# Attention in eight tiles: V sums normalized in PSUM, and another order of the drain and the last part

## What was changed

The copy of the V sum goes; all tiles are normalized from their bank, and the next tile's sum waits for the normalization instead of the copy. In the loop the three normalization steps stand together ahead of the chunk's maximum. The first scan has timetable step 29 instead of 30. Behind the loop, the order of GpSimd's seed and products, of the reductions, the `rows` and the `u` products on TensorE, and of one scan against the mean on DVE is changed, and the mean's products are split from `rows`.

```diff
-          ... "decay": [29, 29, 30, 30, 31], "u": [29], "scan": [30]}
+          ... "decay": [29, 29, 30, 30, 31], "u": [29], "scan": [29]}
...
                 if name == "seed_decay":
                     pool.wait_ge(s_o, TILES)
+                    pool.wait_ge(s_dt[p], 1)
+                    pool.wait_ge(s_negA, 1)
...
-            for i in range(SG[LAST]):
+            for i in range(3):
                 tail(LAST, "b_diag", i)
+            tail(LAST, "seed_decay", 0)
             tail(LAST, "dta", 0)
-            tail(LAST, "seed_decay", 0)
             tail(LAST, "seed", 0)
-            for i in range(1, 4):
-                tail(LAST, "dta", i)
+            tail(LAST, "dta", 1)
+            tail(LAST, "b_diag", 3)
+            tail(LAST, "dta", 2)
+            tail(LAST, "dta", 3)
...
-            def copy_o(t):
-                act.wait_ge(s_pv, NG * (t + 1))
-                wait(act, s_o, t)
-                act.activation(oraw[:], o_bank[:, 0:RW], ACT.Copy).then_inc(s_oraw, 1)
...
-                    if t >= 2 and c == 1:
-                        copy_o(t - 2)
...
             def normalize_o(t, k):
-                o = oraw if t < TILES - 2 else o_of(t)
+                o = o_of(t)
                 if k == 0:
-                    if t < TILES - 2:
-                        dve.wait_ge(s_oraw, t + 1)
-                    else:
-                        dve.wait_ge(s_pv, NG * (t + 1))
+                    dve.wait_ge(s_pv, NG * (t + 1))
                     dve.reciprocal(rinv[:], o[:, DC:DC + 1]).then_inc(s_norm, 1)
...
                     if t >= 2 and c == 1:
-                        normalize_o(t - 2, 0)
+                        for k in range(3):
+                            normalize_o(t - 2, k)
                     chunk_max(t, c)
-                    if t >= 2 and c == 1:
-                        normalize_o(t - 2, 1)
                     if t >= 1:
                         low_of_group(t - 1, c)
-                    if t >= 2 and c == 1:
-                        normalize_o(t - 2, 2)
...
             tail(LAST, "scan", 3)
+            tail(LAST, "scan", 4)
             tail(LAST, "mean", 0)
-            for i in range(4, 8):
+            for i in range(5, 8):
...
                 if g == 0 and t < TILES - 1:
-                    wait(pe, s_oraw, t)
+                    wait(pe, s_o, t)
...
-            tail(0, "u", 5)
             tail(0, "reduce", 0)
             transpose_o(last)
             project_out(last - 1)
             project_v(last)
+            tail(0, "u", 5)
             tail(0, "u", 6)
...
             tail(0, "reduce", 2)
+            tail(LAST, "rows", 0)
+            tail(0, "reduce", 3)
             tail(LAST, "dtx_cols", 0)
-            tail(0, "reduce", 3)
-            tail(LAST, "u", 0)
-            tail(LAST, "u", 1)
-            tail(LAST, "rows", 0)
-            tail(LAST, "u", 2)
-            tail(LAST, "u", 3)
+            tail(0, "reduce", 4)
+            tail(0, "reduce", 5)
+            for i in range(4):
+                tail(LAST, "u", i)
+            tail(LAST, "mean", 0)
             tail(LAST, "u", 4)
-            tail(0, "reduce", 4)
             tail(LAST, "u", 5)
-            tail(0, "reduce", 5)
+            tail(0, "reduce", 6)
             tail(LAST, "u", 6)
-            tail(0, "reduce", 6)
+            tail(0, "reduce", 7)
             tail(LAST, "u", 7)
-            tail(0, "reduce", 7)
```

More of the change, by code:

```diff
@@ L80 @@
           "dt": [27], "dtx": [27], "dta": [28, 28, 28, 28, 29, 30, 30, 31], "b_diag": [28, 28, 28, 28],
-          "dtx_cols": [28], "dtx_low": [28], "decay": [29, 29, 30, 30, 31], "u": [29], "scan": [30]}
+          "dtx_cols": [28], "dtx_low": [28], "decay": [29, 29, 30, 30, 31], "u": [29], "scan": [29]}
 POOL_BY_TURNS = [f"{name} {i}" for i in range(4) for name in ("dta", "b_diag")]
@@ L308, in build_program @@
     s_pt, s_ptH, s_ptL = sem("prob_transposed"), sem("prob_high"), sem("prob_low")
-    s_pv, s_oraw, s_norm, s_o = sem("pv_summed"), sem("pv_copied"), sem("normalize_steps"), sem("o_normalized")
+    s_pv, s_norm, s_o = sem("pv_summed"), sem("normalize_steps"), sem("o_normalized")
     s_oT, s_ao = sem("o_transposed"), sem("ao_summed")
@@ L1387, in tail @@
                         pe.matmul(out_ps[0:NQ, HW * h:HW * h + HW], rc[:, h, :], ident[:], start=h == 0, stop=False)
+                if name == "mean":
                     pe.wait_ge(s_dxL, NP)
```

## The computation

```python
x = x + xattn(layernorm(x), ctx)      # 64 queries, 1601 keys, 16 heads of 64
x = x + ssm(layernorm(x))             # rmsnorm, projections, softplus(dt), scan over 64 tokens:
                                      #   h = exp(dt*A)*h + dt*B*x ; y = sum_n h*C ; (y + x*D) @ out_proj.T
x = x + ffn(layernorm(x))             # activations and weight quantized by blocks of 32, one product
# xattn: softmax(q k^T / 8) v, heads joined, @ Wo + bo
```

## Where the time went without the edit

| | |
|---|---|
| median of 3 runs | 180.06 us (179.74 to 180.38) |
| profiled execution | 180.8 us; span of its slowest core 179.2 us |
| other cores' spans | 176.9 to 178.9 us |
| busy, share of span | PE 83%, PEld 75%, DVE 56%, ACT 43%, POOL 35% |
| chain that ended last | PE 71%, DVE 8%, issue 5%, DMA 4% |

### Its profile

The page is one execution under the profiler, slowest core; times in us unless marked ns, Lnnn a source line. Parts: engine busy times, 40 slices in busy tenths (PEclk is TensorE's granted clock), DMA queues, the critical chain, the costliest instruction groups (busy, mean ns, idle before and its releaser), DMA issues.

```text
span 179.2 us, 3491 instructions; the slowest of 8 cores (176.9 to 179.2 us)
## 1 busy us (share of the span) xinstructions
PE 149.1 (83%) x969; PEld 134.4 (75%) x969; DVE 99.9 (56%) x213; ACT 76.9 (43%) x217; POOL 62.1 (35%) x87
## 2 busy tenths in 40 slices
PE   5645999899999999999999707998987299999423
PEld 5634998798989999998999606997875188888211
DVE  1281646587475385665563893147726566592451
ACT  2132078777547455445456710725124388310010
POOL 4054053732102000001156995011527899700000
PEclk9955599999999999999999965559999855699975
DMA  3999999200000000000070000000001600000000
GB/s 73 222 277 309 291 314 209 59 0 0 4 0 5 0 4 0 4 0 4 2 234 0 4 0 0 2 0 2 4 0 39 197 4 2 0 2 0 5 0 15
DMA packets 6289, 10.23 MB, mean 57 GB/s; under 512 B 925, under 2 KB 3902, under 8 KB 6142
## 3 DMA queue, kind: packets, MB, share of 16 engines
q1 hardware_dynamic: 6270, 10.00, 20.2%
HBM read 9.92 MB, written 0.08 MB: 56 GB/s over the span
## 4 chain that ended last, share of the span: by engine, by line
PE 71%; DVE 8%; issue 5%; DMA 4%; SPq 3%; POOL 3%; ACT 2%; DVEq 0%; ACTq 0%; POOLq 0%
PE bank L1292 12%; PE bank L1432 8%; PE bank L1275 7%; PE bank L1294 5%; DMA decay<-wq 4%; PE bank L1343 4%; PE bank L1256 4%; PE bank L1414 4%; PE bank L1262 3%; PE bank L1259 3%; PE bank L1265 3%; PE bank L1266 3%; DVE olow L978 3%; PE bank L1326 2%; PE bank L1329 2%
## 5 line engine op out<-in xcount | busy, mean ns | idle before, releaser
L1292 PE MATMUL bank<-rows,ptH 128*128 128x386 f32 (+1 forms) x104 | 35.9, 395 | 0.7 <-DVE qpL L939 0.7
L953 DVE TENSOR_REDUCE cmax<-bank 128x1 f32<-128x384 f32 (+2 forms) x32 | 18.1, 566 | 16.5 <-PE bank L1266 16.3
L1294 PE MATMUL bank<-rows,ptL 128*128 128x194 f32 (+1 forms) x104 | 27.3, 262 | 0.0
L718 ACT ACTIVATE ptH<-bank 128x384 fp32r<-128x384 f32 (+1 forms) x32 | 16.5, 518 | 24.7 <-PE bank L1275 24.5
L964 DVE TENSOR_TENSOR ptL<-bank,ptH 128x384 fp32r<-128x384 f32 (+1 forms) x32 | 18.7, 586 | 12.4 <-ACT ptH L718 12.3
L1067 DVE TENSOR_TENSOR_SCAN state<-decay,bank 128x512 f32<-128x512 f32 x16 | 19.0, 1209 | 7.9 <-PE bank L1417 5.0
L1292 PEld LDWEIGHTS bank<-rows,ptH 128*128 128x128 f32 (+1 forms) x104 | 20.9, 201 | 0.9 <-issue 0.9
L1294 PEld LDWEIGHTS bank<-rows,ptL 128*128 128x128 f32 (+1 forms) x104 | 21.2, 204 | 0.2
L1275 PE MATMUL bank<-ident,prob 128*128 128x128 f32 (+1 forms) x104 | 17.9, 293 | 0.0
L1432 PE MATMUL bank<-decay,ident 128*128 128x256 f32 x64 | 17.7, 415 | 0.0
L710 ACT ACTIVATE prob<-bank,nmax 128x384 f32<-128x384 f32 (+2 forms) x32 | 17.3, 593 | 0.7 <-DVE nmax L957 0.6
(11 more groups left out here) (243 smaller groups left out, 283.5 us busy)
## 6 DMA issues: line engine op xcount, KB each, us to landing
decay<-wq SPq DMA_DIRECT2D x4, 256.0 KB, 7.9
decay<-wk SPq DMA_DIRECT2D x4, 256.0 KB, 7.9
wo_s<-wo SPq DMA_DIRECT2D x1, 1024.0 KB, 10.5
bcr<-bc_scratch SPq DMA_DIRECT2D x2, 512.0 KB, 4.5
ct<-bc_scratch SPq DMA_DIRECT2D x2, 512.0 KB, 5.0
state<-ctxT SPq DMA_DIRECT2D x4, 192.0 KB, 6.6
bcr<-ctx SPq DMA_DIRECT2D x2, 288.0 KB, 10.4
state<-ctxT SPq DMA_DIRECT2D x2, 256.0 KB, 5.8
```

What stands on the lines that cost most here:

```text
L953: ins = dve.tensor_reduce(cmax[:, t % 2, c:c + 1], bank[c][:, 0:n], AX.X, ALU.max)
L1292: pe.matmul(o_of(t)[:, 0:RW], ptH[i % PT_BUFS][0:m, k, :], rows[0:m, k0 + k, :], start=k0 + k == 0, stop=False)
L1294: last = pe.matmul(o_of(t)[:, 0:RH], ptL[i % PT_BUFS][0:m, k, :], rows[0:m, k0 + k, 0:RH], start=False, stop=k0 + k == KT - 1)
```

## Timing with the edit

Run time went down by 5.7%.

The changed kernel takes 169.56 us (median of 4 runs, 169.07 to 170.1) against 179.9 us before: ratio 0.943, 95% interval 0.938 to 0.947.

What follows compares the result with a forecast made beforehand. TensorE sets the pace, almost never idle in the tile loop, so its waits and the clock at which it resumes count. Sum: 180.06 - 12.7 + 1 + 1.5 - 3.5 = 166.4 us, range 161 to 174.

Steps and rivals of the forecast that it cites:

- bank held in the middle tiles: Middle tiles: next V sum waits for the normalization to release the bank, 0.3 us in five or six tiles, 1.5 us lost.
- stall and low clock in tile 7 and the drain: Last tile: nearly all the 6.6 us TensorE wait goes, following work regains 6.1 us at high clock; 12.7 us, less 1.
- new order of the last part: Last part: two reductions and residual rows move into an idle stretch, seed about 1.5 us sooner; 3.5 us gained.
- less about 1 us for waits on exp and copies that were hidden: TensorE work after the last-tile stall: hidden waits on exp and copies take about 1 us off the 12.7 us gain.
- The rival told in the prediction: Multiply reading the bank stays blocked by GpSimd's burst, also blocks next V sum, every tile waits: about 183 us; slower 0.04.

## Looking back

### Why the prediction was right on the whole, and which terms were off

The main cause of the 10.3 us is one DVE instruction. In the kernel before, the multiply of tile 5 read its tile from SBUF while GpSimd issued products back to back, and took 5.29 us where it takes 0.31 us otherwise. TensorE waited 6.57 us behind it and then ran until 121.35 us, 12.6 us of work, at the lower clock. The prediction named this stall and this loss of clock, and the runs bear it out. One added wait that lets GpSimd stand aside, with the copy, the SBUF operand and all orders kept, brought the multiply to 0.34 us; the kernel took 171.86 us in its fastest execution and 175.2 to 176.2 in three others, against 180.13. The changed kernel with the copy put back had the multiply at 5.68 us again and took 177.67 us; and that kernel with GpSimd standing aside took 168.29 us. So neither the bank, nor the work taken off ScalarE, nor the order is needed to remove the stall.

The Trainium skill, page "SBUF — State Buffer", section "Who interferes with whom", calls the SBUF port pair that DVE and GpSimd share an exclusive lock. The traces agree that the multiply is kept out by GpSimd's products. They show more than one instruction's wait: five products, from 100.34 to 105.3 us, passed ahead of it. The Trainium skill, page "VectorE: DVE Perf Modes", section "Why PSUM operands drop a tier", says that DVE has one read port for PSUM, so that an operand there rules out the mode that needs both SBUF read ports; that fits 0.42 us from the bank undisturbed in the burst, against 0.31 us from SBUF when GpSimd is idle.

The forecast was 166.4 us; the measured 169.56 us is 3.2 us above it. Term by term, on core 7 of the profiled executions, between events of the trace:

| term | forecast, us | measured, us |
|---|---|---|
| bank held in the middle tiles | +1.5 | +1.43 (first to seventh maximum, 67.29 to 68.72) |
| stall and low clock in tile 7 and the drain | -12.7 + 1 = -11.7 | -6.95 (seventh to eighth maximum) and -3.45 (from there to the last residual, 22.27 to 18.82) = -10.40 |
| new order of the last part | -3.5 | -1.40 (last residual to last state sum, 32.65 to 31.25) |
| sum | -13.7 | -10.37 |

Here "last residual" is the last addition to the residual behind attention. The means of eight cores are +1.42, -10.21 and -2.12 us. The span of core 7 fell by 11.7 us; the other 1.4 us lie ahead of the first maximum, where nothing was edited and where the eight cores of one execution differ by up to 2 us.

The held bank was right in sum by luck: the prediction had 0.3 us in five or six tiles, and it is 0.42, 0.46 and 0.56 us in three; the others lose nothing. TensorE's recorded waits at these three are 0.21, 0.22 and 0.35 us; where the rest goes was not traced. The kernel with the copy put back has these tiles at 10.9, 10.8 and 12.9 us where the change has 11.2, 11.2 and 13.6.

The stall was right in kind. Of the 6.6 us wait that was to go nearly whole, 0.45 us stayed, for the first scan. Under-sized was the step "less about 1 us for waits on exp and copies that were hidden": at the high clock, TensorE is idle 2.1 us between 100 and 116 us (4.00 less 3.42, 3.41, 3.49 and 3.60 busy), where the kernel before was 4.00 of 4.00 busy at half clock between 112 and 120. The first scan is 0.45 us of this and the copy of the transposed tile 0.72 us. Work done at half clock hides waits, so what the clock gives back is less than the shorter rows promise. By its own rows the prediction would have had 5.9 us for the work at the high clock (12.9 times 0.86/1.89) and wrote 6.8; it gave no reason for these 0.9 us, and without them it would have been further off.

In the last part, the new order brought what was counted; what the sum put at nothing is that the last part can lose its clock earlier once the loop is shorter. The stretch from the last residual to the last state sum, means of eight cores:

| | old order of the last part | new order |
|---|---|---|
| copy, multiply held off | 33.0 us | 29.6 us |
| copy, GpSimd standing aside | 33.9 us | 29.5 us |
| bank read | 34.8 us | 30.9 us |

The first scan is at step 30 in the two kernels with copy and old order, at 29 in the others.

The new order is worth 3.5 to 4.4 us in each row, near the 3.5 us forecast. The prediction gave no sum for this number, so the match is partly luck, and only part of it is the order itself: on cores that are at the lower clock for 13.7 us of this stretch, the old order takes 32.3 to 32.7 us (kernel before) and the new one 31.0 to 31.4 us (the change), some 1.3 us less. The rest came with less time at the lower clock: 6.8 us on six of eight cores with the new order and the copy.

With the bank read the stretch is 0.9 to 1.8 us longer than with the copy. In the change, the clock falls at 124.7 to 126.6 us on six of the eight cores, two to three microseconds after the last residual, where the kernel before held it for seven to eight. On the two other cores it held until 134.0 and 137.6, and they have the shortest spans, 165.3 and 165.9 us. That the stall is gone does not explain this by itself: with the copy back and GpSimd standing aside the stall is gone too, and seven of eight cores held their clock for 14 us after the last residual; the eighth lost it after 3 us, which with a longer low stretch behind it cost 1.9 us. Why the clock falls at that place on some cores and not on others, and what the bank read has to do with it, stays open; nothing was run to force it.

The rival told in the prediction, that the multiply would stay blocked when it reads the bank, did not come: it takes 0.42 us in all eight tiles, in tile 5 inside the burst.

### What to carry to other kernels

Look at the longest single instruction of a group, not only at its mean: one DVE instruction at 17 times its usual length, beside an unbroken run of GpSimd, was worth some 9 us here. There are two ways out, to read the operand from PSUM or to let GpSimd wait once at the right place; the second cost 0.4 us of an engine with time to spare, the first holds a bank longer and cost TensorE 1.4 us. Measure a gain stage by stage, up to the end: up to the last residual the change gained 8.9 us over the same kernel without the bank read (mean of eight cores, from the first maximum on), and 1.3 us of it were given back through the clock in a stage that the edit of the loop does not touch.

### What the runs showed that was not expected

The blocked multiply did not get its turn at the end of the GpSimd product that was running, but after five more of about 1.0 us each, on every core with nearly the same length (5.28 to 5.29 us). With the copy put back in the changed kernel it again let five pass (5.68 us). What lets it in there was not tried. The step right behind it, which reads two tiles from SBUF, took 0.70 us in that burst (0.92 us with the copy put back, 1.12 us with GpSimd standing aside in the old order) instead of 0.41: it was held for less than one product.

An early stretch of low clock removed does not leave the later one where it was: the last part lost its clock at 138.5 to 142 us before, and at 124.7 to 126.6 us on most cores after, sooner by more than the 9.5 us that the work ahead of it gained. It need not come so: with the copy back and GpSimd standing aside, seven of eight cores kept it until 135.2 to 138.1 us.
